# A pairwise-product network: the first places in two steps, the last moves and the last pairs in two parts

**Profile.** How to read it: one execution, slowest core, us unless ns; L and a number is a source line. 1 busy time by engine, 2 the same in 40 slices (tenths; PEclk the granted TensorE clock), 3 DMA queues, 4 the chain that set the end, 5 groups by cost and what they waited for, 6 DMA issues and landing times.

```text
span 596.4 us, 1696 instructions
## 1 busy us (share of the span) xinstructions
PE 136.1 (23%) x204; PEld 50.0 (8%) x204; DVE 416.8 (70%) x247; ACT 139.9 (23%) x337; POOL 440.2 (74%) x430
## 2 busy tenths in 40 slices
PE   0000000522322200604122310414042510050545
PEld 0000000210100000201010100201010100020222
DVE  3203499989911499989951379998970359999960
ACT  0000007033221215123222113303422210521232
POOL 6777777777777777777777777777777777777860
PEclk9999999856655655756575755576565565575657
DMA  6122332221223221221122222221112122112200
GB/s 144 13 14 13 13 13 13 14 13 14 13 13 14 13 14 12 11 13 12 12 12 13 11 12 12 13 13 11 12 11 12 12 12 12 13 11 12 33 11 1
DMA packets 19448, 9.50 MB, mean 16 GB/s; under 512 B 9824, under 2 KB 19437, under 8 KB 19437
## 3 DMA queue, kind: packets, MB, share of 16 engines
q0 software_dynamic: 13312, 6.84, 20.9%
q1 hardware_dynamic: 6126, 2.57, 1.9%
HBM read 8.85 MB, written 0.01 MB: 15 GB/s over the span
## 4 chain that ended last, share of the span: by engine, by line
POOL 67%; issue 28%; ACT 2%; DMA 1%; PE 1%; another core or an unknown queue 0%; DVE 0%; ACTq 0%
POOL rows L273 67%; ACT pair_rows L490 1%; DMA rows<-in_L_rec_tables,which 1%; ACT pair_rows L478 0%; PE ps_h L663 0%; DMA raw<-in_r_sparse_inputs 0%; PE ps_end L663 0%; ACT pair_rows L500 0%; ACT ps_copy L456 0%; PE ps_copy L675 0%; ACT hidden L514 0%; ACT scores L536 0%; ACTq L118 0%; DVE bounded L314 0%
## 5 line engine op out<-in xcount | busy, mean ns | idle before, releaser
L273 POOL DMA_INDIRECT rows<-in_L_rec_tables,which x416 | 424.7, 1021 | 135.2 <-issue 133.0
L334 DVE TENSOR_TENSOR prod<-ps_copy,rows 128x1664 f32<-128x1664 f32 (+12 forms) x103 | 194.4, 1913 | 107.0 <-issue 104.9
L354 DVE TENSOR_REDUCE pairs<-prod 128x76 f32<-128x2432 f32 (+13 forms) x73 | 195.4, 2682 | 1.1 <-remote 1.1
L611 PE MATMUL ps_h<-field_rows,wz 128*128 128x512 f32 x96 | 59.8, 789 | 264.1 <-issue 195.6
L626 PE MATMUL ps_h<-pair_rows,w_pair 96*128 96x512 f32 (+2 forms) x64 | 52.0, 972 | 156.2 <-issue 135.9
L467 ACT COPY field_rows<-rows_T 32x512 f32<-32x512 f32 (+1 forms) x112 | 58.7, 524 | 80.0 <-issue 78.6
L456 ACT COPY ps_copy<-rows 128x128 f32<-128x128 f32 (+2 forms) x63 | 21.2, 339 | 178.7 <-DMA rows<-in_L_rec_tables,which 143.3
L490 ACT COPY pair_rows<-pairs_T 32x256 f32<-32x256 f32 (+1 forms) x96 | 33.5, 349 | 85.7 <-issue 85.0
L611 PEld LDWEIGHTS ps_h<-field_rows,wz 128*128 128x128 f32 x96 | 24.0, 260 | 301.9 <-issue 271.3
L365 DVE STREAM_TRANSPOSE rows_T<-rows 128x512 f32<-128x512 f32 (+1 forms) x28 | 18.5, 662 | 43.4 <-DMA rows<-in_L_rec_tables,which 43.3
L626 PEld LDWEIGHTS ps_h<-pair_rows,w_pair 96*128 96x128 f32 (+2 forms) x64 | 18.2, 304 | 186.9 <-issue 183.0
(11 more groups left out here) (37 smaller groups left out, 39.3 us busy)
## 6 DMA issues: line engine op xcount, KB each, us to landing
rows<-in_L_rec_tables,which POOLq DMA_INDIRECT x416
wz<-in_L_rec_w_z SPq DMA_DIRECT2D x1, 768.0 KB
field_rows<-rows_T SPq DMA_DIRECT2D x16, 32.0 KB
w_pair<-in_w_low SPq DMA_DIRECT2D x1, 288.0 KB
w_back<-in_w_high SPq DMA_DIRECT2D x1, 288.0 KB
raw<-in_r_sparse_inputs SPq DMA_DIRECT2D x1, 156.0 KB, 2.3
w<-in_L_rec_W SPq DMA_DIRECT2D x1, 128.0 KB
dense_in<-in_r_dense_inputs SPq DMA_DIRECT2D x1, 104.0 KB
```

The source lines that it names most:

```text
L273: nc.gpsimd.indirect_dma_start(rows[:, r % 2, f, k, :], None, table_rows, bass.IndirectOffsetOnAxis(ap=which[:, t, f:f + 1], axis=0),).the ...
L334: ins = nc.vector.tensor_tensor(products(r, s)[:, 0:tiles, at:at + g + 1, :], own.broadcast_to([P, tiles, g + 1, E]), rows[:, r % 2, 0:g + ...
L354: nc.vector.tensor_reduce(pairs[:, 0:tiles, first:end], products(r, s)[:, 0:tiles, :, :], AX.X, ALU.add)\
L611: ins = nc.tensor.matmul(ps_h0[:, h, :], wz[:, j, h * P:(h + 1) * P], field_rows[:, j, :, :, :].rearrange("p q t b -> p (q t b)"), start=( ...
```

**Old kernel.**

| what | value |
|---|---|
| median of 3 runs | 597.8 us (596.87 to 597.89) |
| profiled execution: its time, its span | 598.49 us, 596.4 us |
| GpSimd busy | 440.2 us (74%) |
| VectorE busy | 416.8 us (70%) |
| ScalarE busy | 139.9 us (23%) |
| TensorE busy | 136.1 us (23%) |
| chain that ended last, by engine | POOL 67%, issue 28%, ACT 2%, DMA 1%, PE 1% |

**Computes.**

```python
embed = tables[jnp.arange(FIELD_NUM)[None, :], sparse_inputs]     # (2048, 26, 32)
z = embed
p = jnp.einsum('bfe,bge->bfg', embed, embed)
l_z = jnp.einsum('bfe,feh->bh', z, w_z)                           # h: 256
l_p = jnp.einsum('bfg,fgh->bh', p, w_p)
l_1 = relu(concatenate([l_z + l_p + l_b, dense_inputs], axis=-1)) # 256 + 13
h = relu(l_1 @ W1 + b1)                                           # 128
return sigmoid(h @ Wf + bf)
```

**Patch.** The places of the first four tiles are made in two steps, fields 0 and 1 first and fields 2 to 25 after; GpSimd waits for the second step ahead of field 2. In the last round SyncE moves chunk 4 (the fifth) and chunk 5 (the sixth) with 16 DMAs each, half as large as before, each set after its own chunk was turned, and TensorE waits for each chunk by itself. Also in the last round the last 64 pairs are turned in two parts. Place 0 is turned by VectorE ahead of the last field's sum and laid in all four quadrants by ScalarE; place 1 is turned and laid as before, two quadrants by VectorE and two by ScalarE.

```diff
--- before.py
+++ after.py
@@ -46,6 +46,8 @@
     K = BANK // P
     ROUNDS = TILES // K
     FIRST_TILES = K
+
+    FIRST_FIELDS = 2
     NU = len(UNITS[0])
     NS = len(STAGES[0])
@@ -182,12 +184,14 @@
         pool_multiplied = sem("pool_multiplied")
         pool_added = sem("pool_added")
         pool_summed = sem("pool_summed")
-        rows_moved = sem("rows_moved")
+        rows_moved = [sem(f"rows_moved_{j}") for j in range(*MOVES[SP_MOVE])]
         rows_turned = sem("rows_turned")
         rows_laid = sem("rows_laid")
         pairs_turned = sem("pairs_turned")
         pairs_laid = sem("pairs_laid")
         tail_turned = sem("tail_turned")
+        first_place_turned = sem("first_place_turned")
+        first_place_laid = sem("first_place_laid")
         lz_summed = sem("lz_summed")
         lp_summed = sem("lp_summed")
         hidden0_made = sem("hidden0_made")
@@ -237,14 +241,14 @@
             r = ROUNDS - 1
-            first, end = MOVES[SP_MOVE]
-            sp.wait_ge(rows_turned, CH * r + end)
-            sp.wait_ge(lz_summed, MOVED * (r - 1) + end)
-            for q in range(QUADS):
-                for u in range(PER):
-                    sp.dma_start(field_rows[Q * u:Q * (u + 1), first:end, q, :, :].rearrange("p c k b -> p c (k b)"),
-                                 rows_T[Q * q:Q * (q + 1), first:end, u, :, :].rearrange("p c k b -> p c (k b)"))\
-                        .then_inc(rows_moved, DMA)
+            for j in range(*MOVES[SP_MOVE]):
+                sp.wait_ge(rows_turned, CH * r + j + 1)
+                sp.wait_ge(lz_summed, MOVED * (r - 1) + j + 1)
+                for q in range(QUADS):
+                    for u in range(PER):
+                        sp.dma_start(field_rows[Q * u:Q * (u + 1), j, q, :, :].rearrange("p k b -> p (k b)"),
+                                     rows_T[Q * q:Q * (q + 1), j, u, :, :].rearrange("p k b -> p (k b)"))\
+                            .then_inc(rows_moved[j - MOVES[SP_MOVE][0]], DMA)
             sp.wait_ge(scored, ROUNDS + 1)
             sp.dma_start(out.rearrange("b o -> o b"), scores[:, :]).then_inc(stored, DMA)
@@ -259,15 +263,17 @@
             nc.gpsimd.affine_select(out=ident[:, :], in_=ident[:, :], compare_op=ALU.not_equal, fill=1.0, base=0,
                                     pattern=[[-1, P]], channel_multiplier=1).then_inc(ident_made, 1)
             for r in range(ROUNDS):
-                if r == 0:
-                    pool.wait_ge(which_made, 1)
                 if r == 1:
-                    pool.wait_ge(which_made, 2)
+                    pool.wait_ge(which_made, 3)
                 if r >= 2:
                     pool.wait_ge(multiplied, NS * (r - 1))
                     pool.wait_ge(rows_turned, CH * (r - 1))
                 for f in range(NF):
+                    if r == 0 and f == 0:
+                        pool.wait_ge(which_made, 1)
+                    if r == 0 and f == FIRST_FIELDS:
+                        pool.wait_ge(which_made, 2)
                     for k in range(K):
                         t = K * r + k
                         nc.gpsimd.indirect_dma_start(
@@ -305,16 +311,17 @@
         @block.vector
         def _(dve):
-            def indices(n, first, end):
-
-                part = (slice(None), slice(first, end), slice(None))
+            def indices(n, first, end, first_field, end_field):
+
+                part = (slice(None), slice(first, end), slice(first_field, end_field))
                 nc.vector.tensor_scalar(wrap[part], raw[part], 0.0, float(VOCAB), ALU.is_lt, ALU.mult)\
                     .then_inc(wrap_made, 1)
                 dve.wait_ge(wrap_made, n)
                 nc.vector.scalar_tensor_tensor(out=bounded[part], in0=raw[part], scalar=float(VOCAB - 1),
                                                in1=wrap[part], op0=ALU.min, op1=ALU.add).then_inc(bounded_made, 1)
                 dve.wait_ge(bounded_made, n)
-                starts = field_start[:, :].rearrange("p (o f) -> p o f", o=1).broadcast_to([P, end - first, NF])
+                starts = field_start[:, first_field:end_field].rearrange("p (o f) -> p o f", o=1)\
+                    .broadcast_to([P, end - first, end_field - first_field])
                 nc.vector.scalar_tensor_tensor(out=which[part], in0=bounded[part], scalar=0.0, in1=starts,
                                                op0=ALU.max, op1=ALU.add).then_inc(which_made, 1)
@@ -378,14 +385,21 @@
                                         pairs[:, :, BLOCK * first:BLOCK * end].rearrange("p k (c x) -> p k c x", x=BLOCK))\
                         .then_inc(pairs_turned, 1)
                 else:
-                    nc.vector.transpose(pairs_T[:, TAIL, :, 0:LAST, :].rearrange("p k u b -> p k (u b)"),
-                                        pairs[:, :, EARLY:NP]).then_inc(pairs_turned, 1)
+                    place = 1 if r == ROUNDS - 1 else 0
+                    nc.vector.transpose(pairs_T[:, TAIL, :, place:LAST, :].rearrange("p k u b -> p k (u b)"),
+                                        pairs[:, :, EARLY + Q * place:NP]).then_inc(pairs_turned, 1)
+
+            def turn_first_place():
+
+                dve.wait_ge(summed, NS * (ROUNDS - 1) + LAST_NS - 1)
+                dve.wait_ge(pairs_laid, NPM * (ROUNDS - 1))
+                nc.vector.transpose(pairs_T[:, TAIL, :, 0, :], pairs[:, :, EARLY:EARLY + Q]).then_inc(first_place_turned, 1)
             def lay_tail(r):
                 if r:
                     dve.wait_ge(lp_summed, (TAIL + 1) * r)
-                for u in range(LAST):
+                for u in range(1 if r == ROUNDS - 1 else 0, LAST):
                     for q in range(QUADS // 2):
                         ins = nc.vector.transpose(pair_rows[LATE + Q * u:LATE + Q * (u + 1), TAIL, q, :, :],
                                                   pairs[Q * q:Q * (q + 1), :, EARLY + Q * u:EARLY + Q * (u + 1)])
@@ -406,10 +420,11 @@
             dve.wait_ge(raw_in, DMA)
             dve.wait_ge(start_made, 1)
-            indices(1, 0, FIRST_TILES)
+            indices(1, 0, FIRST_TILES, 0, FIRST_FIELDS)
+            indices(2, 0, FIRST_TILES, FIRST_FIELDS, NF)
             nc.vector.memset(dense_in[:, :, :], 0.0).then_inc(dense_zeroed, 1)
             dve.wait_ge(rest_in, DMA)
-            indices(2, FIRST_TILES, TILES)
+            indices(3, FIRST_TILES, TILES, 0, NF)
             dve.wait_ge(dense_turned, 1)
             for u in range(K):
                 ins = nc.vector.tensor_scalar(dense_T[:, :, :, u, :],
@@ -433,6 +448,8 @@
                             multiply(r, s)
                     if s:
                         add_up(r, s - 1)
+                        if r == ROUNDS - 1 and s == LAST_NS - 1:
+                            turn_first_place()
                         for m in range(NPM):
                             if stage_of(r, FIELD_END[m]) == s - 1:
                                 turn_pairs(r, m)
@@ -492,10 +509,17 @@
                 if u == PLACES - 1:
                     ins.then_inc(pairs_laid, 1)
+            def lay_first_place():
+                act.wait_ge(first_place_turned, 1)
+                act.wait_ge(lp_summed, (TAIL + 1) * (ROUNDS - 1))
+                for q in range(QUADS):
+                    ins = nc.scalar.copy(pair_rows[LATE:LATE + Q, TAIL, q, :, :], pairs_T[Q * q:Q * (q + 1), TAIL, :, 0, :])
+                ins.then_inc(first_place_laid, 1)
+
             def lay_last_pairs(r):
                 act.wait_ge(pairs_turned, NPM * (r + 1))
-                for u in range(LAST):
+                for u in range(1 if r == ROUNDS - 1 else 0, LAST):
                     for q in range(QUADS // 2, QUADS):
                         ins = nc.scalar.copy(pair_rows[LATE + Q * u:LATE + Q * (u + 1), TAIL, q, :, :],
                                              pairs_T[Q * q:Q * (q + 1), TAIL, :, u, :])
@@ -581,6 +605,7 @@
             for u in range(PLACES):
                 lay_pairs(r, 1, u)
             lay_last_rows(r)
+            lay_first_place()
             lay_last_pairs(ROUNDS - 1)
             make_hidden0(ROUNDS - 1)
             make_hidden1(ROUNDS - 1)
@@ -604,7 +629,7 @@
                 if r and j == 0:
                     pe.wait_ge(hidden0_made, HALVES * r)
                 if r == ROUNDS - 1 and move_of(j) == SP_MOVE:
-                    pe.wait_ge(rows_moved, DMA * QUADS * PER)
+                    pe.wait_ge(rows_moved[j - MOVES[SP_MOVE][0]], DMA * QUADS * PER)
                 else:
                     pe.wait_ge(rows_laid, NM * r + move_of(j) + 1)
                 for h in range(HALVES):
@@ -621,6 +646,8 @@
                 if c == TAIL:
                     pe.wait_ge(rows_laid, NM * (r + 1) - (1 if r == ROUNDS - 1 else 0))
                     pe.wait_ge(tail_turned, r + 1)
+                    if r == ROUNDS - 1:
+                        pe.wait_ge(first_place_laid, 1)
                 n = block_rows(c)
                 for h in range(HALVES):
```

**Estimate beforehand.** GpSimd's gathers were taken to bound most of the run and ScalarE to set the end. The terms -0.25 + 0.4 + 2.2 made about +2.3 us: 600.1 us, range 597.6 to 601.6 us.

**After the run.** Run time stayed within half a per cent, up by 0.46%.

The change makes the kernel slower by 2.8 us: 599.89 us (median of 8 runs, 599.32 to 600.69) against 597.07 us for the kernel before (8 runs, 596.50 to 597.89; the first three of them had a median of 597.8 us). The ratio is 1.0046, with a 95% interval of 1.0035 to 1.0057, or 2.1 to 3.4 us.

A forecast was written before the change was run, and what follows sets the result against it.

The forecast's parts named there:

- two more ScalarE copies: Last pairs: place 0 wholly on ScalarE makes its twelve copies fourteen, at 0.93 to 1.44 us each: +1.9 to +2.9, say +2.2 us.
- the pace is one of instructions and not of the copies: ScalarE's last twelve copies: held by the rate at which instructions reach it, not by data; 0.93 to 1.44 us a step.
- starting place 0 sooner: Last pairs on ScalarE: it helps nothing, since ScalarE doesn't stand still for the turned pairs before.
- The first places: Start of the kernel: three small VectorE operations get shorter, the gathers start earlier and pass that to the end: -0.25 us.
- TensorE's clock: TensorE's last block: with more idle time before it, its matmuls may run at the lower clock: about +0.4 us.
- The chunk sums that now ran early: TensorE, last round: one chunk's sums run long before 574.13 us, but TensorE then waited for ScalarE anyway: 0 us.
- The moves: Last round, two sets of DMAs: nothing gained, as TensorE waited for ScalarE anyway: 0 us.

**Why the prediction came out right, and which term it missed.**

**The main cause: two more ScalarE copies at an end that ScalarE sets.** The change took 599.89 us against 597.07 us. Splitting the last 64 pairs puts place 0 wholly on ScalarE, so that its run of copies behind the pair blocks goes from twelve to fourteen, and TensorE's last block waits for the last of them. The last copy began at 587.93 us instead of 584.95 us. Two added copies into an unread buffer, with nothing else changed, took 0.58 us of busy time and cost 1.9 us (ratio 1.0032, 1.0020 to 1.0045). With the split kept and two of place 0's four copies given to VectorE, the kernel took 597.90 us, and with the whole split put back 597.87 us: 2.0 us less than the change in both. The prediction had this cause and priced it at 2.2 us, from the spacing of the copies: 0.93 to 1.44 us each where one is busy for 0.29 us.

**That the pace is one of instructions and not of the copies: right.** The prediction inferred it from copies that waited for nothing and yet were spaced. With a wait of 8 us put ahead of the first of these copies, eight ran back to back at 0.32 us, the last began at 584.99 us as against 584.95 us, and the time was the same (ratio 1.0000, 0.9989 to 1.0010). Hence also why starting place 0 sooner brought nothing: it was turned at 573.79 us and laid from 582.34 us on.

**The first places: right in the trace, too small for the times.** Priced at -0.25 us for making the row numbers of fields 0 and 1 first. With that alone, the last ScalarE copy began 0.33 us sooner. Timing could not resolve it (ratio 0.9997, 0.9984 to 1.0009).

**TensorE's clock: the lower level came, its price isn't settled.** The prediction put +0.4 us, without a working from rows, on more idle time before the last block. After 8.37 us of idle time the granted clock was 0.50, that is 1.2 GHz, where it was 1.00, or 2.4 GHz, after 2.78 us of it in the kernel with the added ScalarE wait. The Trainium skill (TensorE: Matmul & The Clock Gate, What's actually happening) states these two levels, the lower one for an idle array; the trace agrees. From the last block's start to the store of the scores the change took 7.76 us and that other kernel 7.39 us, which fits the price. But the one profiled execution of the kernel before took 9.27 us there, at a granted clock of 0.59 from 585 to 592 us, so against that execution the change lost nothing in this stretch. The chunk sums that now ran early (at 564.11 us) saved nothing, as forecast.

**The moves: the step that failed.** The prediction gave the two sets of DMAs 0 us, apart from the clock, because TensorE waited for ScalarE anyway. It looked only at who waits for the moves, and not at what runs beside them: the first set now starts at 532 us, among GpSimd's last gathers. With the moves alone changed, two gathers took 1.36 and 1.96 us, ScalarE's copy of the last field came 0.64 us later, its last copy 1.02 us later, and the kernel lost 1.4 us (ratio 1.0023, 1.0011 to 1.0034). That the moves cost time is shown; by which path isn't. ScalarE's copies of the pair blocks, just ahead of its last twelve, even began 0.29 us earlier (566.49 against 566.78 us). And in the kernel with the split put back, which has the moves and gathers of 1.33 and 1.88 us too, ScalarE's last copy began where it did before (584.97 us).

**The sum.** The prediction's terms made +2.35 us against +2.8 us measured. By the times, the split cost 2.0 us (priced at 2.2), and the moves with the first places 0.7 us by the ratio (1.0011, 0.9999 to 1.0023), where the prediction had 0.15 us with the clock in it. By the position of the last ScalarE copy the single changes add up to +2.81 us (+2.12 for two copies, +1.02 for the moves, -0.33 for the first places), near the +2.98 us of the change, but that is in part luck: moves and first places together shifted it by 0.02 us and not by 0.69 us. That 600.1 us came within 0.2 us of 599.89 us is luck too. The prediction started from the 597.8 us of the first three runs where eight gave 597.07 us, and that made up for what it left out.

**What to carry to other kernels.**

When an engine's small instructions are evenly spaced with no wait before them, price one more by the spacing and not by its busy time. Starting the work sooner or splitting it was worth nothing here: two copies fewer on ScalarE, given to VectorE, brought the time down by 2.0 us. Moving DMAs to an earlier place off the path was not free either (1.4 us): look at what else runs at that time, and time that move by itself.

Before the ends of two spans are compared, look at TensorE's granted clock in the last stretch: here it hid half of the difference (1.4 us of span against 2.8 us of time).

**What was not expected of the hardware.**

ScalarE's copies of 32x128 elements came up mostly 0.7, 1.4 or 2.1 us apart, that is in steps of 0.70 us, though one is busy for 0.29 us. It is not an effect of the tail: the same copies of the third round's pairs, with GpSimd's gathers running beside them, were spaced mostly by 1.40 us (timeline of the kernel before):

```profile
436.09 0.30 ACT L490 COPY pair_rows<-pairs_T 32x128 f32<-32x128 f32 x1 [1.11 <-issue]
437.49 0.29 ACT L490 COPY pair_rows<-pairs_T 32x128 f32<-32x128 f32 x1 [1.10 <-issue]
438.88 0.30 ACT L490 COPY pair_rows<-pairs_T 32x128 f32<-32x128 f32 x1 [1.09 <-issue]
```

What in the supply of instructions sets this step was not tried.
